# Cross-attention: probabilities split in SBUF and turned by DMA, latent keys stacked, scores three batches ahead

**Profile.** One profiled execution on the slowest core, in us unless ns is written; L12 is line 12 of the kernel. 1 busy time (PEld: TensorE's weight loads), 2 busy tenths in 40 slices (PEclk: granted clock), 3 DMA queues, 4 the chain that ended last, 5 costly groups with the idle time before them and its releaser, 6 DMA issues.

```text
span 3466.0 us, 74573 instructions
## 1 busy us (share of the span) xinstructions
PE 2940.7 (85%) x28948; PEld 2144.5 (62%) x29170; DVE 1809.4 (52%) x3307; ACT 1527.4 (44%) x3726; POOL 1094.7 (32%) x1059
## 2 busy tenths in 40 slices
PE   3999999999578859966999899989998999756764
PEld 2787878788355536645777577757776677434431
DVE  4444554455567753344444444444444544557777
ACT  2554555555344432214444444444444544334435
POOL 1333333332144413442222222222222222215454
PEclk9999999999689969987999999999999999968876
DMA  4222222221334350104111211121111110023332
GB/s 170 73 72 75 70 68 72 78 74 49 86 63 82 68 155 19 42 3 143 37 36 61 68 37 36 61 68 37 37 61 56 37 40 30 12 71 81 69 65 79
DMA packets 238048, 220.45 MB, mean 64 GB/s; under 512 B 146692, under 2 KB 154756, under 8 KB 237832
## 3 DMA queue, kind: packets, MB, share of 16 engines
q1 hardware_dynamic: 237832, 217.29, 22.0%
HBM read 158.54 MB, written 25.17 MB: 53 GB/s over the span
## 4 chain that ended last, share of the span: by engine, by line
PE 67%; issue 10%; DVE 10%; ACT 5%; POOL 5%; DMA 2%; SPq 0%; DVEq 0%; ACTq 0%; POOLq 0%
PE bank L1347 60%; PE bank L1431 2%; PE bank L1432 2%; POOL arena L817 2%; DVE arena L1116 1%; POOL arena L821 1%; PE bank L1363 1%; ACT arena L912 1%; DVE arena L346 1%; DMA xn_scratch<-arena 1%; DVE arena L1201 1%; POOL rstd L773 1%; DVE arena L1085 1%; DVE arena L1122 1%; DMA xg<-xn_scratch 1%
## 5 line engine op out<-in xcount | busy, mean ns | idle before, releaser
L1347 PE MATMUL bank<-arena 128*128 128x512 bf16 (+7 forms) x10739 | 1557.4, 300 | 139.0 <-DVE arena L1116 60.9
L1347 PEld LDWEIGHTS bank<-arena 128*128 128x128 bf16 (+2 forms) x10944 | 918.0, 102 | 688.9 <-issue 151.4
L1347 PE MATMUL bank<-xg,arena 128*128 128x256 bf16 (+1 forms) x7584 | 907.3, 277 | 72.3 <-DMA xg<-xn_scratch 38.0
L1347 PEld LDWEIGHTS bank<-xg,arena 128*128 128x128 bf16 (+1 forms) x7584 | 772.6, 106 | 182.4 <-issue 70.6
L1100 DVE TENSOR_TENSOR arena<-bank,arena 128x512 bf16<-128x512 f32 (+2 forms) x448 | 268.7, 600 | 469.6 <-ACT arena L899 469.6
L899 ACT ACTIVATE arena<-bank 128x512 bf16<-128x512 f32 (+2 forms) x448 | 235.4, 525 | 564.3 <-PE bank L1347 564.3
L782 POOL TENSOR_TENSOR arena<-arena 128x512 bf16<-128x512 f32 x256 | 302.8, 1185 | 511.1 <-ACT arena L893 511.1
L790 POOL TENSOR_TENSOR arena<-arena 128x384 f32<-128x384 f32 (+1 forms) x256 | 293.6, 1147 | 485.1 <-DVE arena L1110 485.1
L903 ACT ACTIVATE arena<-bank,arena 128x192 f32<-128x192 f32 x768 | 312.9, 417 | 82.2 <-POOL arena L786 79.7
L1128 DVE TENSOR_TENSOR X<-bank,X 128x512 f32 (+1 forms) x128 | 88.6, 692 | 330.1 <-PE bank L1347 330.1
L786 POOL TENSOR_TENSOR arena<-arena,scales 128x2 f32<-128x2 f32 (+1 forms) x256 | 51.1, 200 | 646.6 <-DVE arena L1104 646.4
(11 more groups left out here) (141 smaller groups left out, 2883.7 us busy)
## 6 DMA issues: line engine op xcount, KB each, us to landing
arena<-in_ctxT SPq DMA_DIRECT2D x64, 1024.0 KB, 7.0
xg<-xn_scratch SPq DMA_DIRECT2D x176, 256.0 KB, 2.8
xn_scratch<-arena SPq DMA_DIRECT2D x80, 256.0 KB, 2.1
wstage<-in_L_xattn_Wq SPq DMA_DIRECT2D x8, 1024.0 KB
wstage<-in_L_xattn_Wo SPq DMA_DIRECT2D x8, 1024.0 KB
X<-in_x SPq DMA_DIRECT2D x4, 1024.0 KB, 9.1
out_x<-X SPq DMA_DIRECT2D x16, 256.0 KB, 2.0
wstage<-in_L_xattn_Wq SPq DMA_DIRECT2D x4, 768.0 KB
```

Source lines behind the costliest of these rows:

```text
L1347: mm = pe.matmul(ps, stat(s), mov(m), start=first and n == 0, stop=last and n == 2, skip_group_check=True)
```

**Old kernel.**

- time, median of 3 runs: 3464.71 us (3461.31 to 3466.65)
- the profiled execution: 3467.86 us, its span 3466.0 us
- busy over the span: PE 2940.7, PEld 2144.5, DVE 1809.4, ACT 1527.4, POOL 1094.7 us
- mean granted TensorE clock: 0.925 of full speed
- chain that ended last: PE 67%, issue 10%, DVE 10%, ACT 5%, POOL 5%, DMA 2%
- 90 to 1000 us (mostly layer 0): PE 833.68, DVE 471.20, ACT 463.00, POOL 298.39 us busy; clock 0.95
- 1960 to 3020 us (mostly layer 3): PE 998.60, DVE 489.52, ACT 490.17, POOL 264.23 us busy; clock 0.99
- transposing DMA in the self-attention layers: 53 in 900 to 3300 us, median 4.4 us from issue to landing

**Reference program.**

```python
# layers 0 and 3: latents (32, 64, 512) after a layer norm, context (32, 128, 512) for the same batches
hidden = concatenate([context, latents], axis=1)          # 192 keys for each batch
q = (latents @ Wq)  ;  k = (hidden @ Wk)  ;  v = (hidden @ Wv)
scores = einsum('bkgqd,bksd->bkgqs', q, k) / sqrt(head_dim)
attn = softmax(scores, axis=-1)
out = einsum('bkgqs,bksd->bkgqd', attn, v)
x = x + out.reshape(...) @ Wo
# the other layers: causal self-attention (1, 4), an expert layer (2), a quantised linear layer (5)
```

**Change tried.** The turn on TensorE and its two PSUM banks are gone. ScalarE writes the HI part of the scaled probabilities from SBUF to SBUF, GpSimd subtracts it for the LO part, and one transposing DMA for each batch turns both. The columns are laid out as context HI (128), latent HI (64), latent LO (64), context LO (128), so that three 128-column chunks hold all. The values of the latents are stored twice, on partitions 0 to 63 and 64 to 127, and the middle chunk meets them in two matmuls; with three for the context, `pv` has five matmuls where it had six. Those values are evicted in four pieces instead of one. The freed banks hold a second set of scores, and scores run three batches ahead of `pv`, the split and DMA two ahead. VectorE takes the maximum of a batch in one instruction. The loop over groups within a head is written out, the context comes in four transfers for each group instead of one, and the loads and splits of the next head's weights are spread over the last groups.

```diff
+        k = self.nf - 4
+        if k == 4:
+            self.early = {0: [(4, 1), (5, 1)], 1: [(6, 1)], 2: [(7, 1)], 3: [(2, 2)]}
+            self.late = {0: [], 1: [], 2: [(0, 2), (1, 2)], 3: [(3, 2)]}
+            self.loads = {(4, 0): [0], (4, 1): [1], (6, 1): [2], (6, 2): [3], (7, 0): [4], (7, 1): [5]}
+            self.splits = {(6, 0): [0], (6, 1): [1], (6, 3): [2], (7, 0): [3]}
+        else:
+            self.early = {0: [(2, 1), (3, 1)], 1: [(4, 1)], 2: [(5, 1)], 3: [(1, 2)]}
+            self.late = {0: [], 1: [], 2: [(0, 2)], 3: []}
+            self.loads = {(4, 0): [0], (4, 1): [1], (6, 2): [2], (7, 0): [3]}
+            self.splits = {(6, 0): [0], (6, 3): [1], (7, 0): [2]}
...
         negmax, nbias, rowsum, rinv = cv([2, 4], F32), cv([2, 4], F32), cv([2, 4], F32), cv([2, 4], F32)
         probs = cv([2, 4, KEYS], F32)
-        pT1 = cv([2, 512], BF16)
-        pT2 = cv([2, 2, 512], BF16)
+        xpb = cv([2, 4, 2 * KEYS], BF16)
+        xpT = cv([GB, 4, 3, P], BF16)
...
+            return v[:, par, part, 0:GB * c.hd].rearrange("p (n m) -> p n m", m=c.hd)
+
+        def vl_view(c, par, part):
+            return vl[:, par, part, 0:GB * c.hd].rearrange("p (t b m) -> p t b m", b=2, m=c.hd)
+
+        def halves():
+
+            return [(b, j) for b in range(2) for j in range(2)]
+
+        def score_view(c, n):
+
+            at = 2 + 2 * (n % 2)
+            return banks[:, at:at + c.sbanks, 0:2 * KEYS].rearrange("p s (j k) -> p s j k", j=2)
...
+        def cross_slots(c, g, last):
+
+            order = []
+
+            def put(what, n, ahead=0):
+                if what in ("scores", "norm", "top"):
+                    ahead, n = divmod(n, GB)
+                if not (last and g + ahead >= NG):
+                    order.append((what, n, ahead))
+            for u in range(GB):
+                put("cin", u, 3)
+                if u == 0:
+                    put("xin", 0, 2)
+                put("pv", u)
+                for n, ahead in c.early[u]:
+                    put("fill", n, ahead)
+                for k in ((0, 1), (2,), (3,), ())[u]:
+                    put("ctx", k, 2)
+                put("top", u + 2)
+                put("scores", u + 3)
+                for n, ahead in c.late[u]:
+                    put("fill", n, ahead)
+                if u % 2:
+                    put("out", u // 2)
+                put("norm", u + 3)
+                if not last:
+                    order += [("load", n, NG - g) for n in c.loads.get((g, u), ())]
+                    order += [("w", n, NG - g) for n in c.splits.get((g, u), ())]
+            if not last and g == NG - 1:
                 order += [("w", n, 1) for n in c.out_w]
             return order
 
+        def cross_first(c):
+
+            nq = c.nf - 4
+            own = [("cin", k, U) for U in (0, 1) for k in range(KC)] + [("xin", 0, 0), ("xin", 0, 1)]
+            own += [("ctx", k, 0) for k in range(KC)] + [("cin", k, 2) for k in range(KC)]
+            own += [("fill", n, 0) for n in range(c.nf)] + [("ctx", k, 1) for k in range(KC)]
+            own += [("scores", 0, 0), ("norm", 0, 0)] + [("fill", n, 1) for n in range(nq // 2)]
+            own += [("scores", 1, 0), ("top", 0, 0), ("norm", 1, 0)] + [("fill", n, 1) for n in range(nq // 2, nq)]
+            return own + [("scores", 2, 0), ("top", 1, 0), ("norm", 2, 0)]
...
             def head(h, last):
-                with eng.Fori(0, NG // 2 - 1) as i:
-                    for par in (0, 1):
-                        for what, n, ahead in cross_order(c, True, True, False):
-                            run(what, n, ahead, h * NG + i * 2 + par, par, h, i * 2 + par)
-                for par in (0, 1):
-                    for what, n, ahead in cross_order(c, par == 0 or not last, not last, par == 1 and not last):
-                        run(what, n, ahead, h * NG + (NG - 2 + par), par, h, NG - 2 + par, par == 1)
+                for g in range(NG):
+                    for what, n, ahead in cross_slots(c, g, last):
+                        G = g + ahead
+                        step(what, n, h * NG + G, G % 2, h + G // NG, G % NG)
+            for what, n, U in cross_first(c):
+                step(what, n, U, U % 2, 0, U)
             with eng.Fori(0, KV - 1) as h:
                 head(h, False)
             head(KV - 1, True)
...
+                def step(what, n, U, par, h, g):
+                    late = not (isinstance(U, int) and U < 2)
+                    if what == "cin":
+                        if late:
+                            sp.wait_ge(sm["ctx_ok"], t0["ctx_ok"] + (U - 1) * KC)
+                        sp.dma_start(cstage[:, par, n, :], a["ctxT"].rearrange("(k p) t -> p k t", p=P)[:, n, g * (GB * S):(g + 1) * (GB * S)]
+                                     ).then_inc(ctx_in[par][n], 16)
+                    elif what == "xin":
+
+                        if late:
+                            sp.wait_ge(sm["proj_full"], t0["proj_full"] + (U - 1) * c.nf)
+                        for t in range(GT):
+                            sp.dma_start(xg[:, par, t].rearrange("p s k t -> p (s k t)"),
+                                         scratch[g * GT + t].rearrange("p s k t -> p (s k t)")).then_inc(xg_in[par], 16)
+                    elif what == "top":
+
+                        sp.wait_ge(sm["plo_ok"], t0["plo_ok"] + U * GB + (n + 1))
+                        sp.sem_inc(sm["pt_go"], 1)
+                        if not (isinstance(U, int) and U == 0):
+                            sp.wait_ge(sm["pv_full"], t0["pv_full"] + U * GB + (n - 3))
+                        sp.sem_inc(sm["pt_go"], 1)
+                        sp.dma_start(xpT[:, n, 0:c.pairs].rearrange("p j s t -> p (j s) t"),
+                                     xpb[:, n % 2, 0:c.pairs].rearrange("p j m -> p (j m)"), transpose=True).then_inc(pt_in[n % 2], 16)
+                    elif what == "load":
                         chunk_in({"w_hi": t0["w_hi"] - c.nw}, c, n, h)
...
+                    elif what == "top":
+
+                        pool.wait_ge(sm["top_ok"], t0["top_ok"] + U * GB + (n + 1))
+                        p32, both = probs[:, n % 2, 0:c.pairs, :], xpb[:, n % 2, 0:c.pairs, :]
+                        pool.tensor_tensor(both[:, :, KEYS:KEYS + L], p32[:, :, S:KEYS], both[:, :, S:KEYS], ALU.subtract)
+                        pool.tensor_tensor(both[:, :, KEYS + L:2 * KEYS], p32[:, :, 0:S], both[:, :, 0:S], ALU.subtract).then_inc(sm["plo_ok"], 1)
...
-                pool.memset(pT2.bitcast(F32), 0.0).then_inc(sm["zero_ok"], 1)
...
+                    elif what == "ctx":
+                        if late and n == 0:
+
+                            act.wait_ge(sm["proj_full"], t0["proj_full"] + (U - 2) * c.nf + (c.nf - 1))
+                        act.wait_ge(ctx_in[par][n], 8 * t0["ctx"] + (U - par) * 8 + 16)
                         act.activation(cT[:, par, HI, n, :], cstage[:, par, n, :], ACT.Copy).then_inc(sm["ctx_hi"], 1)
-                        return
-                    J = U * GB + n + t0["exp_ok"]
-                    if what == "fill":
-                        src, dst = fill_io(c, c.fills[n], par, HI)(proj_ps[n % 2])
+                    elif what == "fill":
+                        kind, m = c.fills[n]
                         act.wait_ge(sm["proj_full"], t0["proj_full"] + U * c.nf + (n + 1))
-                        act.activation(dst, src, ACT.Copy).then_inc(sm["proj_hi"], 1)
-                    elif what == "exp":
+
+                        if late and (kind == "kc" or kind == "q" and m == 0):
+                            act.wait_ge(sm["s_full"], t0["s_full"] + (U - 1) * GB)
+                        if late and kind == "vc":
+                            act.wait_ge(sm["pv_full"], t0["pv_full"] + (U - 1) * GB)
+                        if kind == "vl":
+                            for b, j in halves():
+                                src, dst = latent_io(c, proj_ps[n % 2], par, HI, b, j)
+                                e = act.activation(dst, src, ACT.Copy)
+                        else:
+                            src, dst = fill_io(c, c.fills[n], par, HI)(proj_ps[n % 2])
+                            e = act.activation(dst, src, ACT.Copy)
+                        e.then_inc(sm["proj_hi"], 1)
+                    elif what == "scores":
                         act.wait_ge(sm["nbias_ok"], t0["nbias_ok"] + U * GB + (n + 1))
+
+                        if not (isinstance(U, int) and U == 0 and n < 2):
+                            act.wait_ge(sm["plo_ok"], t0["plo_ok"] + U * GB + (n - 1))
                         for j in range(c.pairs):
-                            e = act.activation(probs[:, n % 2, j, :], score_ps[j // 2][:, (j % 2) * KEYS:(j % 2 + 1) * KEYS],
+                            e = act.activation(probs[:, n % 2, j, :], score_view(c, n)[:, j // 2, j % 2, :],
                                                ACT.Exp, bias=nbias[:, n % 2, j:j + 1], scale=c.scale,
```

(93 more changed lines are left out.)

49 lines of the change are left out of this document (10 added, 39 removed).

**Outcome.** Slower: a run takes 1.5% more time than it did.

The changed kernel takes 3515.70 us (median of 4 runs, 3509.18 to 3522.03), the kernel before 3465.25 us in the same comparison. The ratio is 1.0147, with a 95% interval of 1.0127 to 1.0168: slower by 50 us, clear of the noise but within the 2% that count as the same time, where 3040 us was forecast. The profiled execution took 3522.03 us.

What follows compares the result with a forecast made beforehand. The prediction took TensorE to bound both cross layers. From 3465 us it took 467 (turns 369, matmuls 30 and 18, waits some 50) and gave back 40 for ScalarE and split seams: about 3040 us, range 2970 to 3130.

Steps and rivals of the forecast that it cites:

- TensorE sets the pace: Both cross layers: TensorE is busy 834 of 910 and 999 of 1060 us, so what leaves it should leave the span.
- GpSimd's new subtractions fit a batch: Layer 3: GpSimd's subtractions, estimated at 1.8 us on top of 1467 ns, fit a batch of 9 us.
- The turns cost 369 us: Both cross layers: removing all turns from TensorE saves 369 us, with no idle time ahead to absorb it.
- One of six matmuls of the values' product less, 48 us: Each batch's product with the values: one matmul dropped saves 30 us in layer 3 and 18 us in layer 0.
- Some 50 us of waits for the split of the turned probabilities come back: Both cross layers: waits come to 51 and 16 us; scores three batches ahead win back some 50 us.
- ScalarE becomes tight in the first cross layer: Layer 0: batch falls from about 6.1 to 5.0 us, ScalarE needs about 3.9; with split seams, 40 us given back.
- The strongest way to a slower kernel is the transfer queue: Transposing DMA's queue: 2 us stalls in 256 batches add 512 us, ending about 3550 us; slower had chance 0.05.

**Why the prediction was wrong.**

The main cause of the slowdown is an order on GpSimd. The change put the subtractions that make the low part of the probabilities on GpSimd, and in its list they stand ahead of the multiplication that makes the bias of the next scores. That multiplication takes 0.2 us, but ScalarE's exponentials wait for it: 73 us in the two cross layers before, 549 us after. ScalarE works its own list in order too (in one group of layer 3 the eviction started 4.8 us after TensorE had finished its product), so the evictions behind the exponentials come late, and TensorE stands before the output weights for one of them, 188 us in all where it was 3 us. With nothing but the multiplication put ahead of the subtractions the kernel took 3369.2 us instead of 3515.7. With the multiplication given to VectorE it took 3314.3 us. So this order costs 146.5 us, and having the bias on GpSimd at all, behind the context's subtractions and the scaling too, 201.4 us; with the bias on VectorE the rest of the change is faster than the kernel before by 153 us (3314.3 against 3467.7 in that comparison). The kernel before has its bias on GpSimd as well, and what it would win by the same move wasn't run. On this the Trainium skill ("Perfetto Trace Analysis", Tensor Engine Instruction) says that VectorE, ScalarE and GpSimd work strictly first in, first out, while TensorE may pull weight loads forward. These runs agree for GpSimd: an exchange of two neighbours in its list alone moved 146.5 us.

Point by point:

- **TensorE sets the pace, and what leaves it should leave the span "as long as no other engine or wait takes its place".** The condition was right and it is what broke. In the first cross layer TensorE wasn't busy for 28 of 779 us before and for 124 of 848 us after.
- **GpSimd's new subtractions fit a batch.** This is the step that failed in kind. They were put at 1.8 us in layer 3 and take 1.8 (0.67 and 1.16), and they do fit: GpSimd is busy for 41% of the span. The sum asked whether the engine had the time and not what stands behind the new work in its list. The answer was the bias, which belongs to a chain of maximum, bias, exponential and eviction that comes back to TensorE.
- **The turns cost 369 us.** This term was mis-sized, and it is the largest miss in the sum. The prediction added up the busy times of two groups, and a matmul is drawn with its latency while the next one is already running. Doubling all 1536 turns cost 149.5 us. The trace of before had it: the turns of a batch start 0.11 us apart, though each is listed at 0.27 us.

```profile
2755.02 0.27 PE L1431 MATMUL bank<-identf,arena 128*128 128x128 f32 x1
2755.13 0.27 PE L1432 MATMUL bank<-identf,arena 128*64 128x128 f32 x1
2755.24 0.27 PE L1431 MATMUL bank<-identf,arena 128*128 128x128 f32 x1
```

With 149.5 in place of 369 the forecast's sum gives about 3260 us instead of 3040. (A doubling prices one more turn in a row; no run took the turns out alone, with their place in the order.) The Trainium skill ("TensorE: Matmul & The Clock Gate", Back-to-back issue gap) says that the gap between the issues of matmuls in a row is what matters for sustained throughput. These runs bear it out: a turn more cost 0.097 us, near the 0.11 us between starts and far from the 0.27 us drawn.
- **One of six matmuls of the values' product less, 48 us.** About right. Taken from the distance of starts of such matmuls (about 0.22 us at 512 columns and 0.11 us at 256; the 1.24 us for five holds the last one's latency) an estimate is 128 x 0.22 + 128 x 0.11 = 42 us. It was not run alone.
- **Some 50 us of waits for the split of the turned probabilities come back.** They turned into others. TensorE had waited 60 us for the split of the turned probabilities in the two layers; after the change it waits 95 us in the first and 93 us in the second for the eviction of the values' product. Even with the bias on VectorE, it waits 47 us in the two layers for that eviction, 31 us in the second for a fill's and 19 us in the first for the transposed tile.
- **ScalarE becomes tight in the first cross layer, and 40 us are given back for it and the split seams.** ScalarE was short of no time: it was busy for 398 of 848 us. It came late because of the bias. The seams did cost: TensorE waited 45.8 us in the two layers for VectorE's split of the weights, and 5.8 us before.
- **The strongest way to a slower kernel is the transfer queue.** A slower kernel was given 5%, one within 2% of the old time 1%, and the mechanism was another one. TensorE waited less than 1 us for the transposing DMA between the first and the last output product of the first cross layer, and 9.2 us in the whole kernel. The transfers landed in a median of 2.8 us in the first cross layer and 3.7 us in the second. The prediction had the longer round through GpSimd in this sentence, but looked for the delay in the queue behind it and not in GpSimd's own list.

The sum with measured terms: 3465.3 - 149.5 (turns) - 42 (matmuls, estimated from the starts) + 201.4 (GpSimd's list) = 3475 us, against 3515.7. That it comes near is no proof of the terms: the 201.4 us may hold something that the kernel before paid too, since its exponentials waited 73 us for their bias. For the 41 us left there are candidates that were not tried together. Without the four-piece eviction of the latents' values the kernel took 22.8 us less, at a lower granted clock; the first output products of the two cross layers come 12.4 and 12.6 us later in the trace, and the split of the weights was waited for 40 us more. So this part of the sum isn't settled. The seams between heads and the four context transfers were not tried alone; with the bias on VectorE TensorE still waits 24 us for the split of weights.

**What to carry to other kernels.**

When work is moved to an engine with time to spare, ask what stands behind it in that engine's list and who waits for it; here a multiplication of 0.2 us that stood behind two subtractions cost 146.5 us, about as much as the doubled turns (149.5). Put the small instruction that a long chain waits for ahead of the bulky one, or on the engine that has just made its input. And price a run of short matmuls by the distance between their starts, or by doubling them, and not by the busy time or the mean of their group.

**What the runs showed of the hardware that was not expected.**

TensorE's granted clock fell when its waits grew. The first cross layer ran at 0.98 before, 0.93 after the change, and 0.97 with the bias on VectorE; between the last two the same 6468 matmuls were busy for 723.9 and 693.9 us, so a wait cost more than its own length. The clock doesn't follow the busy share alone: between 120 and 960 us the change had 0.93 with TensorE busy for 718 of 840 us, and the kernel with the latents' values in one piece 0.90 with 733 of 840. The level can be read in single stretches. After a wait of 2.77 us, 23 matmuls of 512 columns took 6.81 us, and after one of 2.78 us in another group the same 23 took 5.13 us:

```profile
2517.54 6.81 PE L1353 MATMUL bank<-arena 128*128 128x512 bf16 x23 [2.77 <-DVE arena L1129]
2560.32 5.13 PE L1353 MATMUL bank<-arena 128*128 128x512 bf16 x23 [2.78 <-DVE arena L1129]
```

In the slow one eight weight loads in a row start 0.43 us apart, which is 512 columns at 1.2 GHz, and then the pace is that of 2.4 GHz again. Two of the eight:

```profile
2519.10 0.15 PEld L1353 LDWEIGHTS bank<-arena 128*128 128x128 bf16 x1 [0.28 <-issue]
2519.52 0.15 PEld L1353 LDWEIGHTS bank<-arena 128*128 128x128 bf16 x1 [0.28 <-issue]
```

So the same wait cost 1.7 us more in one group than in the other. What decided between them no run here shows.

Turning by DMA is cheap in its place: the transposing transfers land in a median of 2.8 us in the first cross layer and 3.7 us in the second. The DMA share of the first rose from 0.22 to 0.38 with them, and TensorE waited 0.2 us for them between its first and last output product.
